# Softmax attention layer: one projection per step, behind the values, and the transpose groups between the two turns

### What does this kernel compute?

```python
xn = layer_norm(x, norm_w, norm_b)
q = (xn @ q_w + q_b).reshape(Bx, Tx, H, -1)
k = (xn @ k_w + k_b).reshape(Bx, Tx, H, -1)
att = softmax(einsum('bnhl,bmhl->bnmh', q, k) + (1 - mask) * -1e6, axis=2)
v = ((xn @ v_w + v_b) * src_mask[:, :, None]).reshape(Bx, Tx, H, -1)
y = einsum('bnmh,bmhl->bnhl', att, v).reshape(Bx, Tx, Dx)
h = layer_norm(y, sb_norm_w, sb_norm_b) * (1 + scale) + shift
return x + silu(h) @ out_w + out_b
```

### Which lines change?

Each step now holds at most one projection, behind the values: K in steps 0 to 3, Q in 4 to 7, V in 8 to 11, O in 12 to 15. The transpose groups stand between the two turns: YT in steps 1 to 4, TY in 7 to 10, T in 12 to 15, the last one for the batch after the next. The normalised rows are therefore made two batches ahead, and their statistics in steps 12 to 15, one row tile a step; the first batch has T of batch 1 ahead of its loop.

```diff
-    order = [(name, 0, k) for name in ("T", "K", "Q", "V") for k in range(4)]
+    order = [(name, 0, k) for name in ("T", "K", "Q", "V") for k in range(4)] + [("T", 1, k) for k in range(4)]
     start, slots = len(order), {}
     for b in range(B):
-        around = [("YT", b - 1), ("T", b + 1), ("K", b + 1), ("Q", b + 1), ("TY", b - 1), ("V", b + 1), ("O", b - 1)]
-        mine = [(name, c, k) for name, c in around for k in range(4)]
-        for i, part in enumerate(mine):
-            if 0 <= part[1] < B:
-                at = 2 + i * 2 * (GROUPS - 1) // len(mine)
-                slots.setdefault((b * GROUPS + at // 2, at % 2), []).append(part)
-                order.append(part)
+        at = {}
+        for k in range(4):
+            for g, h, name, c in ((k, 1, "K", b + 1), (4 + k, 1, "Q", b + 1), (8 + k, 1, "V", b + 1), (12 + k, 1, "O", b - 1),
+                                  (1 + k, 0, "YT", b - 1), (7 + k, 0, "TY", b - 1), (12 + k, 0, "T", b + 2)):
+                if 0 <= c < B:
+                    at[g, h] = (name, c, k)
+        for g, h in sorted(at):
+            slots[b * GROUPS + g, h] = [at[g, h]]
+            order.append(at[g, h])
...
@@ block.sync
+                sp.wait_ge(xn_ready, 2 * TT)
+                load(2)
                 for step in range(LEAD):
                     move(step)
...
-                    if g == 2 and b + 2 < B:
-                        sp.wait_ge(xn_ready, (b + 2) * TT)
-                        load(b + 2)
+                    if g == 2 and b + 3 < B:
+                        sp.wait_ge(xn_ready, (b + 3) * TT)
+                        load(b + 3)
...
@@ block.tensor
                 scores_b(2)
+                for part in order[start - 4:start]:
+                    filler(*part)
                 scores_a(0)
...
@@ block.vector
                 mask(0)
+                norm_stats(1, range(TT))
+                norm_means(1)
+                normed(1, range(TT))
...
+                norm_stats(2, range(TT))
+                norm_means(2)
                 maxima(0, 0)
...
-                    if g == 0:
-                        norm_stats(b + 1)
-                    if g == 1 and b + 1 < B:
-                        normed(b + 1)
+                    if g in (0, 1) and b + 2 < B:
+                        normed(b + 2, (2 * g, 2 * g + 1))
+                    if g >= 12 and b + 3 <= B:
+                        norm_stats(b + 3, (g - 12,))
+                    if g == 15 and b + 3 <= B:
+                        norm_means(b + 3)
...
-                    if g == 3 and b >= 1:
-                        y_norm_stats(b - 1)
+                    if 2 <= g < 6 and b >= 1:
+                        y_norm_stats(b - 1, g - 2)
                     if g == 5 and b >= 1:
+                        y_means(b - 1)
+                    if g == 6 and b >= 1:
                         y_normed(b - 1)
```

More of the change, by code:

```diff
@@ L1259, in _ @@
                         store(b - 2)
-                    if g == 2 and b + 2 < B:
-                        sp.wait_ge(xn_ready, (b + 2) * TT)
-                        load(b + 2)
-                    if g == 2 and b == B - 2:
+                    if g == 2 and b + 3 < B:
+                        sp.wait_ge(xn_ready, (b + 3) * TT)
+                        load(b + 3)
+                    if g == 2 and b + 3 == B:
                         sp.wait_ge(xn_ready, B * TT)
@@ L1301, in y_norms @@
                     pool.tensor_tensor(y_rstd[:, :], y_rstd[:, :], minus_half[:, :], ALU.pow).then_inc(y_rstd_ready, 1)
[L1303 to L1310, removed]
+                norms(1)
+                norms(2)
+                for b in range(B):
+                    if b >= 1:
+                        y_norms(b - 1)
+                    biased(b)
+                    if b + 3 <= B:
+                        norms(b + 3)
                 norms(B + 1)
@@ L1353, in turned @@
                     act.activation(prob_t[:, step % PT_RING, i, :], t_bank, ACT.Copy).then_inc(pt_ready, 1)
-                for part in order[:start]:
+                for part in order[:start - 4]:
                     drain(*part)
@@ L1359, in _ @@
                     exps_b(step, 1)
+                for part in order[start - 4:start]:
+                    drain(*part)
                 exps(0, 0)
@@ L1476, in values @@
                     last.then_inc(pv_done, 1)
-                for part in order[:start - 4]:
+                for part in order[:start - 8]:
                     filler(*part)
                 scores_b(0)
-                for part in order[start - 4:start - 2]:
+                for part in order[start - 8:start - 6]:
                     filler(*part)
                 scores_b(1)
-                for part in order[start - 2:start]:
+                for part in order[start - 6:start - 4]:
                     filler(*part)
                 scores_b(2)
+                for part in order[start - 4:start]:
+                    filler(*part)
                 scores_a(0)
@@ L1517, in mask, with norm_stats, norm_means @@
                                       ).then_inc(mask_ready, 1)
-                def norm_stats(b):
+                def norm_stats(b, ts):
                     dve.wait_ge(x_loaded, (b + 1) * 16)
-                    for t in range(TT):
+                    for t in ts:
                         dve.bn_stats(stats[:, t, :], x[:, t, :]).then_inc(stats_ready, 1)
+                def norm_means(b):
                     for t in range(TT):
@@ L1525, in norm_stats, with normed @@
                         dve.bn_aggr(mv[:, t, :], stats[:, t, :]).then_inc(mv_ready, 1)
-                def normed(b):
+                def normed(b, ts):
                     dve.wait_ge(rstd_ready, b + 1)
-                    if b >= 1:
-                        dve.wait_ge(f_full, full("T", b - 1, DT - 1))
-                    for t in range(TT):
+                    dve.wait_ge(f_full, full("T", b - 1, DT - 1))
+                    for t in ts:
                         dve.tensor_scalar(xn[:, t, :], x[:, t, :], mv[:, t, 0:1], rstd[:, t:t + 1],
@@ L1568, in front_xn, with y_norm_stats, y_means @@
                                           ALU.subtract, ALU.mult)
[L1570 to L1573, removed]
+                def y_norm_stats(b, t):
+                    wait_drained(dve, "YT", b, t)
+                    dve.bn_stats(y_stats[:, t, :], y[:, t, :]).then_inc(y_stats_ready, 1)
+                def y_means(b):
                     for t in range(TT):
@@ L1657, in _ @@
                         turn_b(step - 1, 1)
-                    for part in order[start - 4 + 2 * step:start - 2 + 2 * step] if step < 2 else ():
+                    for part in order[start - 8 + 2 * step:start - 6 + 2 * step] if step < 2 else ():
                         drain(*part)
+                norm_stats(2, range(TT))
+                norm_means(2)
                 maxima(0, 0)
@@ L1698, in _ @@
                             front_xn()
-                    if g == 3 and b >= 1:
-                        y_norm_stats(b - 1)
+                    if 2 <= g < 6 and b >= 1:
+                        y_norm_stats(b - 1, g - 2)
                     if g == 5 and b >= 1:
+                        y_means(b - 1)
+                    if g == 6 and b >= 1:
                         y_normed(b - 1)
-                    if g == 8 and b + 1 < B:
+                    if g == 7 and b + 1 < B:
                         mask(b + 1)
@@ L1712, in _ @@
                     drain("YT", B - 1, k)
-                y_norm_stats(B - 1)
+                for t in range(TT):
+                    y_norm_stats(B - 1, t)
+                y_means(B - 1)
                 y_normed(B - 1)
```

### What does the profiler show before the change?

The page is one execution under the profiler, slowest core; times in us unless marked ns, Lnnn a source line. Parts: engine busy times, 40 slices in busy tenths (PEclk is TensorE's granted clock), DMA queues, the critical chain, the costliest instruction groups (busy, mean ns, idle before and its releaser), DMA issues.

```text
span 5515.3 us, 134717 instructions
## 1 busy us (share of the span) xinstructions
PE 5226.9 (95%) x56862; PEld 3108.2 (56%) x56862; DVE 4246.8 (77%) x6020; ACT 2933.7 (53%) x4944; POOL 2907.1 (53%) x956
## 2 busy tenths in 40 slices
PE   8899989998888888879999999999999999999998
PEld 3555545554444444444455666666666666666665
DVE  1466656663666766745299999999999999999996
ACT  0122312222555655532276777767777777776773
POOL 0011100110000000014389999999999999999997
PEclk9999999999999999989999999999999999999999
DMA  7222222222445554446511112012120121211111
GB/s 242 99 65 65 71 75 70 74 63 82 155 143 163 168 163 153 150 134 217 189 43 58 65 54 73 25 63 67 62 67 31 58 67 62 69 45 53 54 61 34
DMA packets 327982, 503.46 MB, mean 91 GB/s; under 512 B 47561, under 2 KB 189514, under 8 KB 317146
## 3 DMA queue, kind: packets, MB, share of 16 engines
q1 hardware_dynamic: 324498, 489.73, 27.7%
q10 hardware_dynamic: 2896, 5.34, 0.3%
HBM read 314.16 MB, written 142.00 MB: 83 GB/s over the span
## 4 chain that ended last, share of the span: by engine, by line
POOL 24%; PE 20%; issue 3%; DVE 3%; ACT 0%; DMA 0%; POOLq 0%; DVEq 0%; SPq 0%; ACTq 0%
POOL sc_state L2256 21%; PE wide L2426 7%; PE wide L2442 7%; PE wide L2399 4%; DVE sc_state L2567 2%; PE wide L2454 1%; POOL sc_diag L2223 1%; POOL sc_y_sum L2233 1%; POOL sc_o_gated L2240 1%; POOL sc_resid L2243 1%; PE wide L2406 1%; PE wide L2381 0%; DVE sc_y_sum L2539 0%; ACT sc_decay L2360 0%; DVE sc_y_sum L2532 0%
## 5 line engine op out<-in xcount | busy, mean ns | idle before, releaser
L2256 POOL TENSOR_TENSOR sc_state<-sc_state,sc_c_rows 128x2048 f32<-128x2048 f32 x512 | 2330.7, 4566 | 122.5 <-DVE sc_state L2567 121.2
L2567 DVE TENSOR_TENSOR_SCAN sc_state<-sc_decay,wide 128x512 f32<-128x512 f32 x2048 | 2335.9, 1199 | 27.9 <-PE wide L2426 20.8
L2426 PEld LDWEIGHTS wide<-sc_diag,sc_du_t 64*64 64x64 f32 x32768 | 1047.8, 133 | 527.0 <-issue 343.4
L2426 PE MATMUL wide<-sc_diag,sc_du_t 64*64 64x128 f32 x32768 | 1218.8, 272 | 20.0 <-DVE sc_state L2567 19.7
L2442 PE MATMUL wide<-sc_state,half 64*64 64x512 f32 x8192 | 1199.2, 592 | 7.4 <-POOL sc_state L2256 7.0
L2360 ACT ACTIVATE sc_decay<-sc_delta,neg_a 128x512 f32<-128x512 f32 x1024 | 723.6, 718 | 448.9 <-DVE sc_state L2567 444.0
L2360 ACT ACTIVATE sc_decay<-sc_delta_x,neg_a 128x512 f32<-128x512 f32 x1024 | 710.1, 717 | 286.7 <-DVE sc_state L2567 282.5
L2442 PEld LDWEIGHTS wide<-sc_state,half 64*64 64x64 f32 x8192 | 405.7, 133 | 168.2 <-issue 126.8
L2399 PE MATMUL wide<-set 128*128 128x512 f32 x1024 | 476.1, 608 | 0.0
L1287 POOL TENSOR_SCALAR l_rstd<-l_mv 128x4 f32<-128x4 f32 x9 | 2.1, 234 | 766.7 <-DVE l_mv L1525 758.7
L1621 DVE CUSTOM_DVE_ANT_0 l_prob<-wide,l_mask_add 128x512 f32<-128x512 f32 x256 | 166.2, 686 | 179.8 <-PE wide L1439 179.8
(11 more groups left out here) (253 smaller groups left out, 7311.7 us busy)
## 6 DMA issues: line engine op xcount, KB each, us to landing
l_prob_bt<-p_d SPq DMA_DIRECT2D x512, 128.0 KB
sc_c_rows<-c_d SPq DMA_DIRECT2D x64, 1024.0 KB, 4.9
p_d<-ahead_xs SPq DMA_DIRECT2D x112, 512.0 KB, 2.9
set<-wz_tiles SPq DMA_DIRECT2D x128, 256.0 KB, 2.7
x<-ahead_out SPq DMA_DIRECT2D x24, 1024.0 KB, 5.0
l_k_tm<-l_k_blocks SPq DMA_DIRECT2D x256, 64.0 KB, 2.0
ahead_x_wk<-x SPq DMA_DIRECT2D x16, 1024.0 KB, 9.0
sc_mx<-mx_d SPq DMA_DIRECT2D x64, 256.0 KB, 2.8
```

What stands on the lines that cost most here:

```text
L2256: pool.tensor_tensor(state[quad % STATES][:, :, :], state[quad % STATES][:, :, :], c_rows[(r * 4 + q) % ROWS][:, :, :], ALU.mult).then_inc ...
L2426: last = pe.matmul(to[cols_to, k, :, :], du_t[slot % 2][rows, k, of * 64:(of + 1) * 64], diag[r % 2][rows, c, k, :, :], start=True, stop=True)
L2567: dve.tensor_tensor_scan(state[quad % STATES][:, step % 4, order], decay[step % DECAYS][:, order], pair[:, i, order], 0.0, ALU.mult, ALU.a ...
```

### How fast was the old version?

| what | value |
|---|---|
| median of 3 runs | 5512.81 us (5511.81 to 5518.28) |
| span of the profiled execution | 5515.3 us |
| PE busy in the span | 5226.9 us (95%) |
| DVE busy in the span | 4246.8 us (77%) |
| ACT busy in the span | 2933.7 us (53%) |
| softmax layer, third to seventh batch | 1672 to 2216 us: in 136 us PE busy 122 to 123, DVE 88 to 94, ACT 79 to 81 |
| waits of PE between 1330 and 2480 us, longest | turn L1455 for ACT's L1353: 120.1 us in 72 waits |

### What was expected?

TensorE sets the pace, by matmuls and the second turn's wait for ScalarE. Six full batches give 39 us, the first some 6, work ahead of the loop about 3: 5512.8 + 48 = 5561, predicted 5560 us, range 5530 to 5578.

### Did it help?

Change in run time: +1.5%.

The kernel after takes 5593.44 us (median of 4 runs, 5592.9 to 5598.49) against 5512.31 us before (5510.79 to 5518.28): a ratio of 1.0147, 95% interval 1.0133 to 1.0162, so 81 us slower. The forecast was 5560 us, between 5530 and 5578: the direction is right, the loss is larger than the range allowed.

What follows compares the result with a forecast made beforehand.

Steps and rivals of the forecast that it cites:

- a step of the new form: Softmax step with four transposes between turns, projection behind the values: 8.53 us scores to scores, 1.17 us of it waiting for ScalarE.
- transposes in the gap are free: Between the two turns: scores reach the second turn after 3.33 us with or without transposes, which hide only some wait.
- spreading the statistics: Light softmax steps: VectorE's lumps of statistics no longer stall them; the saving lies inside the 129.98 us batch already.
- 16 x 8.53 = 136.5 us: Full softmax batch, wait paid in each of 16 steps: 6.5 us over before, 39 us over six batches.
- The first batch: First softmax batch, with 12 projections: should lose some 6 us in the same way as the full ones.
- the part ahead of the loop: Transposes and statistics put ahead of the softmax loop: should lose about 3 us.
- the last batch: Last softmax batch, with O alone: stays about level.
- The other side: Spread load removes ScalarE's wait from every step: 16 x 7.36 = 118 us a batch, about 5430 us; faster, chance 0.08.

### Why was the prediction right in its direction and too low in its size?

**The cause.** The change is slower because it takes the projection out of the gap between the two turns. A turn transposes the probabilities of one head through a PSUM bank, and both turns of a step use the same bank. In the gap TensorE waits for a round trip: scores, VectorE's maxima, ScalarE's first exponential of the next step, and only then ScalarE's emptying of the bank that the second turn needs. In the kernel before, 8 of the 16 steps of a full batch had a projection in that gap, over 3.4 us long, and none of these waited at the second turn. After, every step waits, 1.17 us with four transposes in the gap and 1.6 or more without: 128 waits of 188.9 us in place of 72 of 120.1. With the same change but the projection in the gap and the transposes behind the values, the time fell from 5593.4 to 5390.6 us and no full batch had such a wait left; with ScalarE's two instructions exchanged and nothing else, it fell to 5470.5 us.

The Trainium skill, in "TensorE: Matmul & The Clock Gate", section "Architectural detail: the array is 16× 32×32, not 1× 128×128", says that ScalarE's queue is strictly first in, first out. The trace of the kernel after agrees: in one step the first turn's row ended at 1681.36 us and ScalarE was idle until 1681.52, yet the emptying started at 1682.24, behind the exponential that is issued ahead of it.

**Step for step.** That a step of the new form (transposes between the turns, a projection behind the values) takes 8.53 us, of which 1.17 us is the wait, was read from a step of that form in the trace before, and held to the hundredth in most steps after. That transposes in the gap are free held too: 8.53 us with and without them. That spreading the statistics is worth something in the light steps, yet less than the waits, fits the runs: with projections paired again and the rest of the change kept, a batch took 123.1 us against 129.7 before, though that run changed more than the statistics.

**What failed is the size of a term.** The forecast put a full batch at 16 x 8.53 = 136.5 us, 6.5 over before; measured are 139.6 against 129.7, 9.9 over. Over six batches that is 59.5 us in place of 39, and three quarters of the miss within the layer (75 us against 48). The step that failed is to take one usual step, at a granted clock of 1.00, for all 16. (A small part, 1.8 us over six batches, is the batch it compared with: its 129.98 us was the longest of six, the others took 129.6.)

Two steps of a batch are not usual. In step 11 ScalarE loads the tables for Silu and then again for Exp, 1.28 us each, and the exponential that heads the round trip starts late: the wait is 2.42 us and the step at least 9.34 us. In step 0 nothing stands in the gap, VectorE takes 0.55 us for the reciprocals of the sums first, and the wait is 1.86 or 1.87 us in five of six. In four of the six steps 0 and three of the six steps 11 the granted clock then fell for a part of the step, from 1.00 in the steps around to a mean of 0.84, and the step grew to between 10.35 and 10.92 us. Together steps 0 and 11 lie 17 us above 12 x 8.53: some 11 with the seven falls of the clock, 5 with the table loads, 1 with the reciprocals. Steps 9, 10 and 12 add some 1.4.

None of this was new. The kernel before had its Silu at the end of a step, with a projection in the gap of the next, and paid nothing for it; the load was there in its trace, and the forecast didn't ask what it would meet after the change. The clock fell there too, once in each full batch, at 1.0 to 1.4 us over two steps: the 129.7 us hold that, while 16 x 8.53 holds no fall at all. With Silu replaced by a copy, steps 11 took 8.6 us but for one of 10.24, together 7.3 us less.

The Trainium skill, in "ScalarE: Activation LUTs", section "What ACT_TABLE_LOAD costs", puts a table load at about 1283 ns and a drain of about 1380 ns beside it. The rows here show the first, 1.28 us, and not the second: Silu's row ends at 1757.96, the load follows at 1757.97, and the exponential starts at 1759.27, 0.02 us behind the load.

**The smaller terms.** The first batch cost 9.9 us, not 6, and the part ahead of the loop 4.4, not 3; the last batch lost 1.3 us and was taken as level. Of the rest of the 81 us, 1.2 lie outside the layer in the traces; some 5 are the difference between the profiled executions and the medians, and no trace places them.

**The other side.** The forecast gave a small chance to another outcome, that the spread work frees ScalarE's round trip and the time falls to some 5430 us; the order of dependencies spoke against it, and with the change as it is that order held. But one link of it was only an order of issue, not a dependency of data: exchanging two instructions on ScalarE took most of the wait away, 123 us a batch in place of 139.6.

### What carries over to other kernels?

Filler work on an in-order engine belongs where that engine would otherwise wait, and the longest filler in the longest wait; "evenly, one to a step" is no aim in itself. When a wait is named, ask what the releasing engine was doing just before: here ScalarE sat idle for 1.1 us and then did the other thing first. To forecast a periodic schedule, look in the trace before for a step that has the new form already, but then go through the period for the steps that carry something else (a table load, a reciprocal), since work that was hidden in slack shows again once the slack is gone.

### What did the runs show of the hardware?

The granted clock of TensorE fell here in the midst of steady work. In the kernel after, with a wait of 1.17 to 1.6 us in each step, the usual steps of a full batch ran at 1.00; 7 of the 12 steps 0 and 11, behind a wait of 1.86 or 2.42 us, ran at a mean of 0.84 and some 1.5 us longer, and the other 5 at 1.00, three steps 11 among them with the same wait of 2.42 us. Without Silu one step 11 of a full batch with a wait of 1.67 us was hit, at 0.83 and 1.6 us longer. In the kernel before, five of six steps with a wait of 1.97 us ran at 0.80 to 0.82; the sixth ran at 1.00, in the batch whose step 1 had run at 0.72. With waits of 0.34 and 0.78 us (the bank emptied first) the full batches ran at 1.00 throughout, and so they did with waits of 1.13 to 1.68 us in steps without a projection (projections paired again, the rest of the change kept). Which steps were hit differed with and without Silu, and what decides it isn't settled here. The Trainium skill, in "TensorE: Matmul & The Clock Gate", section "What's actually happening", names the two levels, 1.2 and 2.4 GHz, and says that the throttled one is the default, which activity releases; the falls behind longer idle times agree with that.
